# One recurrence step in two halves of the state's columns, their gate sums in four PSUM banks

## The diff under test

Steps 62 to 111 (`n >= FREE`) run as two halves, k = 0 and k = 1, of 64 columns of the cell and the state (128 channels each). The gate sums of half 0 stay in the two banks of `z_ig`, those of half 1 go to the two banks that the attention used for `peak_ps` and `mix_ps`. VectorE, ScalarE and TensorE do each operation for half 0 and then for half 1, with a second set of semaphores; the output gate (L838) is still one operation. The numbers of products and their shapes stay.

```diff
+        z_half = (z_ig, (peak_ps, mix_ps))
...
+            def cell_half(k, sig, count):
+                part = slice(k * SEGS, (k + 1) * SEGS)
+                dve.wait_ge(sig.ig_act, count)
+                V.scalar_tensor_tensor(i_g[:, part], t_ig[:, part], 1.0, t_ig[:, S + k * SEGS:S + (k + 1) * SEGS],
+                                       ALU.add, ALU.mult).then_inc(sig.i_g_ready, 1)
+                dve.wait_ge(sig.i_g_ready, count)
+                dve.wait_ge(sig.hc_ready, count)
+                V.tensor_tensor(two_c[:, k, :], i_g[:, part], hc[:, k, :], ALU.add).then_inc(sig.c_ready, 1)
+
+            def high_half(k, sig, count, two_h):
+                dve.wait_ge(sig.c_act, count)
+                V.scalar_tensor_tensor(h_hi[:, k, :], t_o[:, k, :], 1.0, t_c[:, k, :], ALU.add, ALU.mult).then_inc(sig.h_hi_ready, 1)
+                V.scalar_tensor_tensor(two_h[:, k, :], t_o[:, k, :], 1.0, t_c[:, k, :], ALU.add, ALU.mult).then_inc(sig.h_ready, 1)
+
+            def low_half(k, sig, count, two_h):
+                dve.wait_ge(sig.h_ready, count)
+                V.tensor_tensor(h_lo[:, k, :], two_h[:, k, :], h_hi[:, k, :], ALU.subtract).then_inc(sig.h_lo_ready, 1)
+
+            def kept_half(k, sig, two_h):
+                V.scalar_tensor_tensor(hc[:, k, :], two_h[:, k, :], 0.5, two_c[:, k, :], ALU.mult, ALU.mult).then_inc(sig.hc_ready, 1)
+
+            def halved_step(n):
+                two_h = h_all[:, :, n % L, :]
+                pair = ((0, first, n + 1), (1, second, n - FREE + 1))
+                for k, sig, count in pair:
+                    cell_half(k, sig, count)
+                for k, sig, count in pair:
+                    high_half(k, sig, count, two_h)
+                for k, sig, count in pair:
+                    low_half(k, sig, count, two_h)
+                for k, sig, count in pair:
+                    kept_half(k, sig, two_h)
...
+            def gates_half(k, sig, n, count):
+                act.wait_ge(sig.ig_ready, count)
+                z = z_half[k][n // PER % 2][:, n % PER * S:(n % PER + 1) * S]
+                A.activation(t_ig[:, :].rearrange("p (g k b) -> p g k b", g=2, k=KC)[:, :, k, :], z.rearrange("p (g b) -> p g b", g=2),
+                             ACT.Tanh, scale=1.0 / Z).then_inc(sig.ig_act, 1)
+
+            def tanh_half(k, sig, count):
+                act.wait_ge(sig.c_ready, count)
+                A.activation(t_c[:, k, :], two_c[:, k, :], ACT.Tanh, scale=0.5).then_inc(sig.c_act, 1)
...
             for n in range(KEPT, STEPS):
-                gates(first, n, n // PER % 2)
+                pair = ((0, first, n + 1), (1, second, n - FREE + 1)) if n >= FREE else ()
+                if n < FREE:
+                    gates(first, n, n // PER % 2)
+                for k, sig, count in pair:
+                    gates_half(k, sig, n, count)
                 if n == KEPT:
                     copy_turned(TILES - 1)
                 output_gate(first, n)
-                cell_tanh(first, n)
+                for k, sig, count in pair:
+                    tanh_half(k, sig, count)
+                if n < FREE:
+                    cell_tanh(first, n)
...
+            def halved_products(n, m):
+                def part(j, c, w, h):
+                    return E.matmul(half_area(m, j)[:, n % PER, :], w[:, c, j * P:(j + 1) * P], h[:, c, :],
+                                    start=False, stop=False, skip_group_check=True)
+
+                pair = ((0, first, n + 1), (1, second, n - FREE + 1))
+                for c, sig, count in pair:
+                    pe.wait_ge(sig.h_hi_ready, count)
+                    for j in range(4):
+                        part(j, c, V_lo, h_hi)
+                        part(j, c, V_hi, h_hi)
+                pe.wait_ge(first.h_lo_ready, n + 1)
+                for j in range(4):
+                    part(j, 0, V_hi, h_lo)
+                pe.wait_ge(second.h_lo_ready, n - FREE + 1)
+                for k, sig, count in pair:
+                    part(k, 1, V_hi, h_lo)
+                    part(KC + k, 1, V_hi, h_lo).then_inc(sig.ig_ready, 1)
...
-                state_products(first, n, t % 2)
+                if n >= FREE:
+                    halved_products(n, t % 2)
+                else:
+                    state_products(first, n, t % 2)
```

More of the change, by code:

```diff
@@ L173, in __init__ @@
                  self.h_hi_ready, self.h_ready, self.h_lo_ready, self.hc_ready) = (sem(kind + n) for n in names)
-        first, again = Signals("first_"), Signals("again_")
+        first, again, second = Signals("first_"), Signals("again_"), Signals("second_")
         swept = sem("swept")
@@ L681, in _ @@
             for n in range(KEPT, STEPS):
-                cell_state(first, n)
-                first_hidden(n)
+                if n >= FREE:
+                    halved_step(n)
+                else:
+                    cell_state(first, n)
+                    first_hidden(n)
+                if n == FREE - 1:
+                    dve.wait_ge(first.hc_ready, FREE + 1)
+                    for state_ready in (second.hc_ready, second.h_lo_ready, second.h_hi_ready):
+                        dve.sem_inc(state_ready, 1)
                 if n == KEPT:
@@ L695, in _ @@
             dve.wait_ge(first.hc_ready, STEPS + 1)
+            dve.wait_ge(second.hc_ready, STEPS - FREE + 1)
             V.tensor_tensor(gaps[:, 0, :, :], h_all[:, :, (STEPS - 1) % L, ends], warm_h[:, :, ends], ALU.subtract)
@@ L1015, in gate_area, with half_area, input_products @@
                 return bank_of[:, 0:PER * per].rearrange("p (s c) -> p s c", c=per)[:, :, g * SEGS:(g + 1) * SEGS]
+            def half_area(m, j):
+                g, k = divmod(j, KC)
+                return z_half[k][m][:, 0:PER * S].rearrange("p (s c) -> p s c", c=S)[:, :, g * SEGS:(g + 1) * SEGS]
             PRODUCTS = 1 + 3 * KC
             IG, ALL = 4 * PRODUCTS, 6 * PRODUCTS
-            def input_products(m, col, which):
+            def input_products(m, col, which, halved=False):
                 for k in which:
@@ L1029, in input_products @@
                         b = (l_hi, l_lo, l_hi)[part][:, c, col]
-                    E.matmul(gate_area(m, j), a, b, start=k in (0, IG), stop=False, skip_group_check=True)
+                    area = half_area(m, j) if halved and j < 4 else gate_area(m, j)
+                    E.matmul(area, a, b, start=k in (0, IG) or halved and k == PRODUCTS, stop=False, skip_group_check=True)
             def tile_columns(t):
@@ L1040, in inputs_ig @@
                 pe.wait_ge(l_lo_done, min(t, TILES - 1) + 1)
-                input_products(t % 2, tile_columns(t), which)
+                input_products(t % 2, tile_columns(t), which, PER * t >= FREE)
             def inputs_o(t):
@@ L1192, in _ @@
             pe.wait_ge(first.h_ready, STEPS)
+            pe.wait_ge(second.h_ready, STEPS - FREE)
             turn_hidden(TILES - 1, TILES - 1)
```

## What the kernel has to compute

```python
# x: (8, 64, 64, 256) f32, one image a core; 4096 tokens of 256 channels
x = x + conv(ln_c(x))          # attention: q, k, v of 32 channels with relu, softmax over 4096 tokens, output projection, relu
t = x as tokens
t = t + ffn(ln_t(t))

def ffn(x):                    # a recurrence over the 4096 tokens, hidden size 256
    xi, xg, xo = x @ U_i + b_i, x @ U_c + b_c, x @ U_o + b_o
    def step(h, c):
        i = sigmoid(xi_t + h @ V_i);  g = tanh(xg_t + h @ V_c);  o = sigmoid(xo_t + h @ V_o)
        c_new = h * c + i * g
        h_new = o * tanh(c_new)
        return h_new, c_new
```

## Baseline

| | |
|---|---|
| device time, median of 3 | 670.13 us |
| the profiled execution's own time | 670.6 us |
| its span, slowest core | 668.7 us |
| spans of the 8 cores | 663.9 to 668.7 us |
| PE busy over the span | 554.6 us (83%) |
| DVE busy | 514.8 us (77%) |
| ACT busy | 438.0 us (65%) |
| chain that ended last, by engine | PE 47%, ACT 27%, DVE 14%, issue 7% |
| chain, gate products of the state (L1051) | 13% |
| chain, input products (L1030) | 11% |
| PE, DVE, ACT busy in 600 to 620 us | 19.21, 12.75, 6.62 us; granted PE clock 1.00 |

### Its profile

One profiled execution on the slowest core, in us unless ns is written; L12 is line 12 of the kernel. 1 busy time (PEld: TensorE's weight loads), 2 busy tenths in 40 slices (PEclk: granted clock), 3 DMA queues, 4 the chain that ended last, 5 costly groups with the idle time before them and its releaser, 6 DMA issues.

```text
span 668.7 us, 24885 instructions; the slowest of 8 cores (663.9 to 668.7 us)
## 1 busy us (share of the span) xinstructions
PE 554.6 (83%) x10325; PEld 463.3 (69%) x10325; DVE 514.8 (77%) x1534; ACT 438.0 (65%) x1087; POOL 367.7 (55%) x418
## 2 busy tenths in 40 slices
PE   0687456798889888889888898888888999999993
PEld 0465134677777677767777776777777898888883
DVE  3689687788888888888888888888865676666664
ACT  2598266778877878787888778787884333333331
POOL 2388356778877886887788778867884000000000
PEclk9999667999999999999999999999997999999997
DMA  7900000000000000000000000000000121111111
GB/s 161 207 3 1 0 1 1 2 3 2 2 2 3 2 3 3 2 2 2 2 3 2 2 3 3 2 3 2 3 3 2 39 54 26 27 27 27 27 26 26
DMA packets 12805, 11.96 MB, mean 18 GB/s; under 512 B 2705, under 2 KB 12690, under 8 KB 12690
## 3 DMA queue, kind: packets, MB, share of 16 engines
q1 hardware_dynamic: 12258, 10.33, 6.9%
q10 hardware_dynamic: 432, 0.02, 0.0%
HBM read 6.15 MB, written 4.19 MB: 15 GB/s over the span
## 4 chain that ended last, share of the span: by engine, by line
PE 47%; ACT 27%; DVE 14%; issue 7%; POOL 1%; DVEq 0%; ACTq 0%; POOLq 0%
PE bank L1051 13%; PE bank L1030 11%; ACT probs L808 8%; ACT probs_hi L806 7%; PE bank L972 6%; PE bank L957 6%; ACT t_ig L833 4%; PE bank L983 3%; DVE chunk_max L512 3%; ACT t_c L842 2%; DVE two_c L614 2%; DVE h_hi L624 2%; DVE i_g L611 2%; PE bank L1070 2%; PE bank L922 2%
## 5 line engine op out<-in xcount | busy, mean ns | idle before, releaser
L349 POOL TENSOR_TENSOR probs_lo<-probs,probs_hi 128x512 f16<-128x512 f32 x256 | 292.0, 1166 | 60.6 <-ACT probs L808 60.3
L512 DVE TENSOR_REDUCE chunk_max<-bank 128x1 f32<-128x512 f32 x256 | 175.2, 684 | 30.8 <-PE bank L957 28.0
L806 ACT ACTIVATE probs_hi<-bank 128x512 f16<-128x512 f32 x256 | 161.8, 632 | 13.7 <-PE bank L972 12.8
L808 ACT ACTIVATE probs<-bank 128x512 f32<-128x512 f32 x256 | 163.9, 640 | 0.0
L972 PE MATMUL bank<-queries,keys 128*128 128x128 f16 x1024 | 103.0, 225 | 35.3 <-ACT probs L808 33.3
L1030 PE MATMUL bank<-l_hi,U_lo 128*128 128x128 f16 x672 | 131.9, 220 | 0.0
L1030 PE MATMUL bank<-l_hi,U_hi 128*128 128x128 f16 x672 | 130.6, 220 | 0.0
L1030 PE MATMUL bank<-l_lo,U_hi 128*128 128x128 f16 x672 | 130.6, 220 | 0.0
L957 PE MATMUL bank<-keys,queries 128*128 128x512 f16 x256 | 101.6, 397 | 18.4 <-DVE chunk_max L512 17.8
L983 PE MATMUL bank<-vals,probs_hi 128*128 128x66 f16 x1024 | 94.7, 193 | 13.7 <-POOL probs_lo L349 13.1
L972 PEld LDWEIGHTS bank<-queries,keys 128*128 128x128 f16 x1024 | 66.5, 100 | 55.8 <-ACT probs L808 52.9
(11 more groups left out here) (186 smaller groups left out, 1323.1 us busy)
## 6 DMA issues: line engine op xcount, KB each, us to landing
x_all<-in_x_dram SPq DMA_DIRECT2D x16, 256.0 KB, 8.8
out_dram<-y_out SPq DMA_DIRECT2D x64, 64.0 KB, 2.1
V_raw<-in_L_ffn_V_i_dram SPq DMA_DIRECT2D x1, 256.0 KB, 8.9
U_raw<-in_L_ffn_U_i_dram SPq DMA_DIRECT2D x1, 256.0 KB, 8.5
V_raw<-in_L_ffn_V_c_dram SPq DMA_DIRECT2D x1, 256.0 KB, 7.8
U_raw<-in_L_ffn_U_c_dram SPq DMA_DIRECT2D x1, 256.0 KB, 7.6
V_raw<-in_L_ffn_V_o_dram SPq DMA_DIRECT2D x1, 256.0 KB, 7.1
U_raw<-in_L_ffn_U_o_dram SPq DMA_DIRECT2D x1, 256.0 KB, 6.7
```

Of the source, the lines that this page charges most:

```text
L349: pool.tensor_tensor(probs_lo[:, k % PARTS, :], probs[:, k % FULL, :], probs_hi[:, k % PARTS, :], ALU.subtract).then_inc(low_done, 1)
L512: V.tensor_reduce(chunk_max[:, c:c + 1], (peak_ps if u else first_peak_ps)[:, :], AX.X, ALU.max).then_inc(peak_read, 1)
L806: A.activation(probs_hi[:, k % PARTS, :], score_ps[k % 2][:, :], ACT.Exp, bias=LN_SHIFT, scale=score_scale)
L808: A.activation(probs[:, k % FULL, :], score_ps[k % 2][:, :], ACT.Exp, bias=LN_SHIFT, scale=score_scale).then_inc(exp_done, 1)
```

## Expected

The prediction took the three-engine loop (2.36 us halved) as first limit and TensorE (about 2.4) as a nearly equal second, so 2.44 us a step; fifty steps saving 0.29 each, 14.3 us in all, gave 655.8 us, range 652.3 to 661.5.

## On the chip

Change in run time: -1.6%.

The kernel after the change takes 659.38 us (median of 6 runs, 658.68 to 660.97); the kernel before took 670.09 us in the same sessions. The ratio is 0.9838, with a 95% interval of 0.9826 to 0.9851: 10.7 us faster.

A forecast was written before the change was run, and what follows sets the result against it.

The forecast's parts named there:

- The loop of 2.73 us is what the change shortens, over 50 steps: Behind the attention, each step is a closed loop through three engines taking 2.73 us; the change touches 50, about 136 us.
- Halves shorten each link: In the halved steps, a DVE operation falls from 292 to about 220 ns, the gates' tanh from 0.40 to about 0.28 us.
- The loop closes over half 1's low part and is about 2.36 us long: In the halved steps, products wait last for half 1's low part; the links from there make about 2.36 us.
- TensorE needs about 2.40 us and is the second limit; two limits so close cost a little more than either, 2.44 us: TensorE keeps all its work, about 2.4 us a step, nearly equal to the loop; a step was taken as 2.44 us.
- The surcharge: In the halved steps, two limits this close cost a little more than either, so 2.44 us was taken.
- Fifty steps save 0.29 each, less a little for the transposes, 14.3 us in all: Fifty steps save 0.29 us each, 14.5 us, less a little in the first eight with two transposes each: 14.3 us.
- Nothing else moves: Outside the 50 halved steps no gain or loss was counted; the end behind the last step stays.

The follow-up runs named there:

- the kernel with both edits: Kernel after the change, with VectorE's four cell operations interleaved and the products of U's low part left out from step 62 on: 2.388 us a step, 655.7 us.

## Afterwards

### Why the prediction was right, and why it was 3.6 us off

The main cause of the 10.7 us: behind the attention a step is a closed loop through TensorE, ScalarE and VectorE, and operations on half the state, overlapped, make that loop 2.470 us long in place of 2.731. Leaving out a tenth of TensorE's products in these steps moved neither the step before (2.732) nor the step after (2.469), while a mere reordering of VectorE's four cell operations brought the step after to 2.402 us. The loop set the step on both sides.

The forecast was 655.8 us, 14.3 us saved; 659.38 us was measured. Its steps one by one:

- *The loop of 2.73 us is what the change shortens, over 50 steps.* Right for 48 of the 50, as those runs show. The first two are not the loop's, see below.
- *Halves shorten each link.* Right. A VectorE operation went from between 284 and 292 ns to between 218 and 226, forecast as 220. The gates' tanh went from 0.40 to 0.276 us, forecast as 0.28, and the tanh of 64 columns took 0.257, forecast as 0.26. The Trainium skill says in "VectorE: DVE Perf Modes", in the section on the TRN2 errata, that operations from SBUF pay a fixed cost per instruction, so that small tiles pay it each time. By that rule half the columns save less than half the time, and the trace agrees: 75 to 77% of the time was left.
- *The loop closes over half 1's low part and is about 2.36 us long.* The route was right, but this is the term that was mis-sized: it is 2.47 us. From one step's gates to the next the links, each from start to start, are: the gates of half 0 0.31 us (forecast 0.30), three waits for a cell product or sum 0.26 each (0.24), half 1's tanh 0.28, full state to low part 0.27 (0.25), low part to the next gates 0.55 (0.51), and two places in VectorE's queue 0.14 each (0.15). Of nine links six were taken too short, together by 0.13 us, and two too long by 0.01.
- *TensorE needs about 2.40 us and is the second limit; two limits so close cost a little more than either, 2.44 us.* TensorE's stream was taken a little long: with VectorE's operations reordered it held every second step at 2.416 us, and without its waits there it would be about 2.35 (an estimate from that trace). The surcharge was wrong as an idea. With TensorE relieved by 0.33 us a step the step after stayed at 2.47, so outside steps 62 to 71 TensorE added nothing to it. That 2.44 came so near 2.47 is partly luck: the loop alone was 0.11 longer than taken, and the 0.08 added for the meeting of two limits covered most of it.
- *Fifty steps save 0.29 each, less a little for the transposes, 14.3 us in all.* Steps 71 to 111 saved 0.261 each. The eight with transposes saved 0.23 each, as every second of them was TensorE's and took 2.53 us. The first two saved nothing: TensorE's input products fill them, in the kernel before too. Together 12.3 us.
- *Nothing else moves.* Not so. At the entry to the halved steps about 0.6 us is lost. The chains of waits of the kernel after and of the kernel before, both with step 61's state products at 520.61 us:

```profile
523.82 0.21 DVE hc L631
...
524.06 0.02 DVEq L724
...
524.25 0.03 DVEq L724
524.28 0.05 issue
524.32 0.64 PE bank L1132 x16
...
527.46 0.70 PE bank L1132 x24
```

```profile
520.61 0.93 PE bank L1051 x24
...
522.15 1.60 PE bank L1030 x28
523.74 0.70 PE bank L1051 x24
524.44 0.78 PE bank L1030 x14
...
525.83 1.12 PE bank L1030 x20
526.94 0.70 PE bank L1051 x24
```

Before, these two steps were TensorE's own: its chain does not break from 520.61 to 526.94. It went on to step 62 at 523.74, as soon as its input products were issued. After, VectorE first finished all of step 61, waited for itself, and raised three semaphores of half 1 one by one (L724), and half 1's products began at 524.32, 0.58 us later; step 63 followed at 527.46, 0.52 us later than before.

The 3.6 us by which the forecast was off are thus 1.4 for the length of 48 steps, 0.6 for two steps that saved nothing, 0.6 lost at the entry and 0.9 ahead of step 58; the last 0.1 is not assigned. Ahead of step 58 the kernel after was 0.9 us later, with single cores reaching that step between 507.5 and 513.3 us in one execution. The kernel before with only its input products of step 62 on reduced, whose part ahead of step 58 is that of before, reached step 58 at 511.3 us in the mean, as late as the kernel after (511.2). So the 0.9 us need not be a cost of the change; with one profiled execution of each it stays open.

The four banks by themselves: with the sums of both halves in one bank, the gates of half 0 have to wait for half 1's last two products, and the step grew from 2.470 to 2.527 us. The Trainium skill says in "PSUM — Partial Sum Buffer", in the section on bank collisions, that two engines must not be in one bank and quadrant at once, even on different addresses. That is why the wait cannot be left out; no run here shows a collision. The banks hold 0.057 of the 0.261 us, and the halving with two banks the other 0.204. Which of its operations gives how much was not taken apart on the chip.

### What to carry to other kernels

When a chain of waits shows one engine only, look inside its busy pieces before calling it the limit. Here 24 products took 0.75 to 0.80 us where 0.70 would do, and that small wait was the sign of a loop through two other engines. Take work off the engine under suspicion, and separately reorder the others at no change of work: one run each tells a loop from a stream. List the steps one by one before taking their mean: here the first of nine was another engine's and hid in it.

When a loop is cut into halves, sum the new loop from start-to-start distances of dependent operations, not from durations, and go round it in the order in which each engine's queue serves both halves. Products of different halves may want banks of their own only because a reader cannot start before the writer of its bank has finished.

### What the runs showed of the hardware that was not expected

- A second semaphore wait ahead of ScalarE's gates cost 0.059 us each step (2.586 against 2.527 us), though the first of the two was met earlier. The two kernels ran on different chips; from the start of the eight low products to the gates their traces show 0.46 and 0.52 us.
- VectorE starts independent operations on 64 columns 0.14 us apart, while each lasts 0.22 us, and dependent ones 0.26 us apart. In the kernel with both edits, five operations in that rhythm had become a link of the loop.
- Three semaphore increments in VectorE's sequencer took 0.22 us (524.06 to 524.28).
